# A message layer with features-first edge data, a compared one-hot and a longer software pipeline

**Profile.** The page is one execution under the profiler, slowest core; times in us unless marked ns, Lnnn a source line. Parts: engine busy times, 40 slices in busy tenths (PEclk is TensorE's granted clock), DMA queues, the critical chain, the costliest instruction groups (busy, mean ns, idle before and its releaser), DMA issues. The chain is left out here.

```text
span 2745.1 us, 39401 instructions
## 1 busy us (share of the span) xinstructions
PE 2060.0 (75%) x9903; PEld 1670.0 (61%) x9903; DVE 1612.8 (59%) x4408; ACT 1176.1 (43%) x3337; POOL 1693.0 (62%) x1704
## 2 busy tenths in 40 slices
PE   4547887988776698998993477887898776666097
PEld 2235776877665587887872466776676443444087
DVE  4247978886963234434333455777798665554066
ACT  1256656575621243443431355555565332223054
POOL 3277756665500777777752777777777777777500
PEclk9755555555555799999996555555557676665599
DMA  5765534454300433333322554445442232223265
GB/s 200 279 175 151 149 107 137 121 147 117 114 1 21 116 91 81 100 100 82 102 73 60 154 143 137 140 144 144 138 122 78 86 92 85 84 79 83 69 228 167
DMA packets 244608, 322.35 MB, mean 117 GB/s; under 512 B 105347, under 2 KB 160932, under 8 KB 243046
## 3 DMA queue, kind: packets, MB, share of 16 engines
q0 software_dynamic: 66560, 163.90, 20.9%
q1 hardware_dynamic: 177797, 155.67, 19.2%
HBM read 257.60 MB, written 63.38 MB: 117 GB/s over the span
## 5 line engine op out<-in xcount | busy, mean ns | idle before, releaser
L693 POOL DMA_INDIRECT e_gathered<-rel_src_table,rel_idx x416 | 428.8, 1031 | 250.6 <-issue 196.8
L1319 POOL DMA_INDIRECT e_gathered<-msg_src_table,src_idx x416 | 404.4, 972 | 275.3 <-POOLq L364 148.8
L1868 POOL DMA_INDIRECT e_kv<-kv_table,src_idx x416 | 411.1, 988 | 195.1 <-issue 122.8
L1882 POOL DMA_INDIRECT rows_by_src<-e_kv,e_row x416 | 423.1, 1017 | 132.7 <-issue 118.7
L1956 PE MATMUL e_ps_q<-e_window,e_spread 64*128 64x128 f32 x1664 | 346.5, 377 | 75.6 <-DVE e_kv L2230 34.9
L1956 PEld LDWEIGHTS e_ps_q<-e_window,e_spread 64*128 64x128 f32 x1664 | 305.5, 276 | 149.4 <-issue 139.6
L2091 ACT ACTIVATE e_spread<-e_offsets,e_minus_lane 64x512 f32<-64x512 f32 x208 | 149.1, 717 | 419.0 <-PE e_ps_q L1956 362.7
L751 PE MATMUL e_ps_r<-e_window,e_spread 64*128 64x128 f32 x832 | 209.3, 428 | 109.0 <-DMA e_window<-rel_dst_table 62.7
L751 PEld LDWEIGHTS e_ps_r<-e_window,e_spread 64*128 64x128 f32 x832 | 180.5, 317 | 134.8 <-issue 68.1
L1582 DVE TENSOR_TENSOR e_shifted<-e_ps_m,e_b 128x512 f32<-128x512 f32 x104 | 71.9, 691 | 296.6 <-PE e_ps_m L1417 287.4
L764 PE MATMUL e_ps_a<-e_typed,e_rel 128*128 128x72 f32 x832 | 196.5, 415 | 51.9 <-DVE e_typed L1008 51.6
(11 more groups left out here) (445 smaller groups left out, 4321.7 us busy)
## 6 DMA issues: line engine op xcount, KB each, us to landing
n_rows<-rows_by_src SPq DMA_DIRECT2D x26, 1032.0 KB
e_offsets<-group_offsets SPq DMA_DIRECT2D x208, 128.0 KB
e_keys<-tile_keys SPq DMA_DIRECT2D x104, 128.0 KB
e_window<-rel_dst_table SPq DMA_DIRECT2D x416, 32.0 KB
e_mixed<-in_edge_attr_dram SPq DMA_DIRECT2D x103, 128.0 KB
rel_src_table<-t_up SPq DMA_DIRECT2D x5, 2560.0 KB
e_gathered<-rel_src_table,rel_idx POOLq DMA_INDIRECT x416
e_gathered<-msg_src_table,src_idx POOLq DMA_INDIRECT x416
```

Of the source, the lines that this page charges most:

```text
L693: pool.indirect_dma_start(gathered[:, q % GS, j, :], None, rel_table, bass.IndirectOffsetOnAxis(ap=rel_idx[:, q * J + j:q * J + j + 1], ax ...
L1319: pool.indirect_dma_start(gathered[:, q % GS, j, :], None, msg_table, bass.IndirectOffsetOnAxis(ap=src_idx[:, q * J + j:q * J + j + 1], ax ...
L1868: pool.indirect_dma_start(kv[:, q % RING, j, :], None, kv_table, bass.IndirectOffsetOnAxis(ap=src_idx[:, q * J + j:q * J + j + 1], axis=0) ...
L1882: pool.indirect_dma_start(in_order, bass.IndirectOffsetOnAxis(ap=row[:, q // 2 % RS, q % 2 * J + j:q % 2 * J + j + 1], axis=0), kv[:, slot ...
```

**Timings so far.**

- time, median of 3 executions: 2733.51 us (2733.47 to 2743.6)
- the profiled execution: its time, its span: 2747.23 us, 2745.1 us
- mean granted TensorE clock, share of full speed: 0.676
- busy in the whole span: PE 2060.0, DVE 1612.8, ACT 1176.1, POOL 1693.0 us
- stage of `messages`: GpSimd's first fetch starts, last starts: 892.1 us, 1422.0 us
- first and last product with the fetched rows (L1410) start: 907.9 us, 1437.6 us
- next stage's first fetch starts (L1868): 1491.56 us
- four products with the fetched rows of a tile (L1410): 1.05 us
- window and edge features product (L1405), W2 (L1417), sum by node (L1426) of a tile: 1.02, 1.06, 1.00 us

**Reference program.**

```python
def _L1_gnn_ref(node_states, edge_index, edge_rel_emb, W1, b1, W2, b2, Wn, bn, gamma, beta):
    src, dst = (edge_index[0], edge_index[1])
    m_input = jnp.concatenate([node_states[src], node_states[dst], edge_rel_emb], axis=-1)
    h = jax.nn.relu(m_input @ W1 + b1)
    messages = jax.nn.relu(h @ W2 + b2)
    agg = jax.ops.segment_sum(messages, dst, num_segments=node_states.shape[0])
    updated = node_states + jax.nn.relu(agg @ Wn + bn)
    return _layer_norm(updated, gamma, beta)

x = _layernorm(x + _L1_gnn_ref(x, edge_index, edge_attr_64, ...), axis=-1)
```

**Modification.** The edge features lie in memory features first (64 x 53125) and are loaded straight into the lower half of `rhs`. VectorE makes the upper half, the one-hot with nodes on partitions, by one comparison of a row of offsets, which a DMA repeats on 64 partitions, with the partition's number; the four transposes and ScalarE's copy of every tile are gone. The other one-hot, `picks`, is made as before. `ps_m` and `ps_a` have two PSUM buffers, `shifted` and `message` three, the rings of fetched rows and of sides eight tiles instead of six. The steps of a tile are spread wider: the own-row products come at the tile's own step instead of one later, the sum by node 4 steps later, its addition 5. A node group takes PARTS = 22 steps instead of 13, with a projection every other step, and its first products use `ps_x` in parts of 3 and 2 instead of a buffer of their own in 4 and 1.

```diff
-            GS, WS, HS = 6, 4, 6
+            GS, WS, HS, KS, AS, MS, PM, SS = 8, 4, 8, 3, 2, 3, 2, 2
...
+            L_MARK, L_HIDE, L_SEND, L_BIAS, L_RELU, L_COLLECT, L_ADD = 2, 1, 2, 3, 3, 4, 5
+            UPDATE, FIRST_ROOT, NORM, SECOND_ROOT, AGAIN, TURN = (0, 2), 5, 6, 7, 8, 9
+            PARTS = TURN + 2 * (KN - 1) + 5
...
-            mixed = tmp("mixed", [P, HS, J, REACH + REL])
+            picks = tmp("picks", [P, HS, J, REACH])
...
-            lhs, rhs = tmp("lhs", [P, WS, D]), tmp("rhs", [P, 2, GE])
-            hidden, shifted, message = (tmp(n, [P, 2, J, D]) for n in ("hidden", "shifted", "message"))
-            ps_t, ps_m, ps_a = psum("ps_t", [P, J, P]), psum("ps_m", [P, J, D]), psum("ps_a", [P, REACH])
-            ps_h = [psum(f"ps_h{s}", [P, J, D]) for s in range(2)]
+            lhs, rhs = tmp("lhs", [P, WS, D]), tmp("rhs", [P, HS, GE])
+            offsets, far = tmp("offsets", [REACH, KS, GE]), tmp("far", [REACH, GE])
+            hidden = tmp("hidden", [P, AS, J, D])
+            shifted, message = (tmp(n, [P, MS, J, D]) for n in ("shifted", "message"))
+            ps_h = [psum(f"ps_h{s}", [P, J, D]) for s in range(AS)]
+            ps_m = [psum(f"ps_m{s}", [P, J, D]) for s in range(PM)]
...
-            ps_n, ps_x, ps_r = psum("ps_n", [P, K4, D]), psum("ps_x", [P, K4, D]), psum("ps_r", [P, 512])
+            ps_x, ps_r = psum("ps_x", [P, K4, D]), psum("ps_r", [P, 512])
+            ps_a = [psum(f"ps_a{s}", [P, REACH]) for s in range(SS)]
...
-                    at = max(READY[g] + 5 if early and g < NG - 1 else Q + 4, at + 1)
-                    for part in range(KN + 8):
+                    at = max(READY[g] + L_ADD + 1 if early and g < NG - 1 else Q + L_ADD, at + 1)
+                    for part in range(PARTS):
                         steps[at + part] = (g, part)
-                    at += KN + 7
+                    at += PARTS - 1
...
                     hold(sp, sides_mm, nw * (q - HS + 1))
-                    hold(sp, a_mm, nw * (q - HS + 1))
-                    s = q % HS
-                    if q < Q - 1:
-                        sp.dma_start(mixed[:, s, :, REACH:REACH + REL], edge_attr_64[q * GE:(q + 1) * GE, :].rearrange("(j p) f -> p j f", p=P)).then_inc(attr_in[s], 16)
-                    else:
-                        sp.dma_start(mixed[0:rest, s, full, REACH:REACH + REL], edge_attr_64[E - rest:E, :]).then_inc(tail_in, 16)
-                        sp.wait_ge(tail_in, 16)
-                        sp.dma_start(mixed[:, s, 0:full, REACH:REACH + REL],
-                                     edge_attr_64[q * GE:q * GE + full * P, :].rearrange("(j p) f -> p j f", p=P)).then_inc(attr_in[s], 16)
+                    hold(sp, spread_made, nw * (q - KS + 1))
+                    sp.dma_start(offsets[:, q % KS, :], near_row[q:q + 1, :].broadcast_to([REACH, GE])).then_inc(near_in[q % KS], 16)
+                    n = min(GE, E - q * GE)
+                    sp.dma_start(rhs[REACH:REACH + REL, q % HS, 0:n], edge_attr_64[:, q * GE:q * GE + n]).then_inc(attr_in[q % HS], 16)
...
-                def sides(q):
-                    s, s2 = q % HS, q % 2
-                    pe.wait_ge(attr_in[s], 16 * (q // HS + 1))
-                    pe.wait_ge(marked, q + 1)
-                    hold(pe, h_out, q - 1)
-                    for w in range(nw):
-                        at = nw * q + w
-                        hold(pe, copied, at)
-                        for j in range(J):
-                            if w == 0:
-                                mm = pe.transpose(ps_t[:, j, :], mixed[:, s, j, :], ident[:, :])
-                            else:
-                                mm = pe.transpose(ps_t[0:REACH, j, :], hot[:, w - 1, j, :], ident[:, :])
-                        mm.then_inc(turned, 1)
-                        if nw > 1:
-                            first_layer(q, w)
-
                 def first_layer(q, w):
                     at = nw * q + w
-                    k = P if w == 0 else REACH
+                    k, side = (P, rhs[:, q % HS, :]) if w == 0 else (REACH, far[:, :])
+                    if w == 0:
+                        pe.wait_ge(attr_in[q % HS], 16 * (q // HS + 1))
+                        hold(pe, h_out, q - AS + 1)
                     pe.wait_ge(win_in[at % WS], 16 * (at // WS + 1))
-                    pe.wait_ge(copied, at + 1)
-                    pe.matmul(ps_h[q % 2][:, :, :], lhs[0:k, at % WS, :], rhs[0:k, at % 2, :], start=(w == 0), stop=False, skip_group_check=True).then_inc(sides_mm, 1)
+                    pe.wait_ge(spread_made, at + 1)
+                    pe.matmul(ps_h[q % AS][:, :, :], lhs[0:k, at % WS, :], side, start=(w == 0), stop=False, skip_group_check=True).then_inc(sides_mm, 1)
...
                 def send(q):
                     pe.wait_ge(h_out, q + 1)
-                    hold(pe, biased, q)
+                    hold(pe, biased, q - PM + 1)
                     for j in range(J):
-                        mm = pe.matmul(ps_m[:, j, :], hidden[:, q % 2, j, :], w2[:, :], start=True, stop=True)
+                        mm = pe.matmul(ps_m[q % PM][:, j, :], hidden[:, q % AS, j, :], w2[:, :], start=True, stop=True)
                     mm.then_inc(m_mm, 1)
 
                 def collect(q):
                     pe.wait_ge(m_out, q + 1)
+                    pe.wait_ge(marked, q + 1)
                     for w in range(nw):
-                        hold(pe, added, nw * q + w)
+                        at = nw * q + w
+                        hold(pe, added, at - SS + 1)
                         for j in range(J):
-                            picked = mixed[:, q % HS, j, 0:REACH] if w == 0 else hot[:, w - 1, j, :]
-                            mm = pe.matmul(ps_a[:, :], message[:, q % 2, j, :], picked, start=(j == 0), stop=(j == J - 1))
+                            picked = picks[:, q % HS, j, :] if w == 0 else hot[:, w - 1, j, :]
+                            mm = pe.matmul(ps_a[at % SS][:, :], message[:, q % MS, j, :], picked, start=(j == 0), stop=(j == J - 1))
                         mm.then_inc(a_mm, 1)
...
-                    for k in range(K4 * half, KN if half else K4):
-                        mm = pe.matmul(ps_n[:, k % K4, :], of_nodes(agg1, g, k), wn[:, :], start=True, stop=True)
+                    hold(pe, xt_ready, KN * g)
+                    if g == 0:
+                        pe.wait_ge(w_out, 2)
+                    for k in range(NT * half, KN if half else NT):
+                        mm = pe.matmul(ps_x[:, k % NT, :], of_nodes(agg1, g, k), wn[:, :], start=True, stop=True)
                     mm.then_inc(n_mm, 1)
...
-                        if 0 <= t - 1 < Q:
-                            first_layer(t - 1, 0)
-                            own(t - 1)
                         if t < Q:
-                            sides(t)
-                        if 0 <= t - 2 < Q:
-                            send(t - 2)
-                        if 0 <= t - 3 < Q:
-                            collect(t - 3)
+                            first_layer(t, 0)
+                            own(t)
+                        if 0 <= t - L_SEND < Q:
+                            send(t - L_SEND)
+                        if 0 <= t - L_COLLECT < Q:
+                            collect(t - L_COLLECT)
...
-                    if part < 2:
-                        update(g, part)
-                    if 6 <= part < KN + 6:
-                        turn(KN * g + part - 6)
-                    if 7 <= part < KN + 7:
-                        project(KN * g + part - 7)
+                    if part in UPDATE:
+                        update(g, UPDATE.index(part))
+                    k, odd = divmod(part - TURN, 2)
+                    if odd == 0 and 1 <= k <= KN:
+                        project(KN * g + k - 1)
+                    if odd == 0 and 0 <= k < KN:
+                        turn(KN * g + k)
...
-                def copy(q, w):
-                    at = nw * q + w
-                    k = P if w == 0 else REACH
-                    act.wait_ge(turned, at + 1)
-                    hold(act, sides_mm, at - 1)
-                    act.copy(rhs[0:k, at % 2, :], ps_t[0:k, :, :].rearrange("k j e -> k (j e)")).then_inc(copied, 1)
-
                 def hide(q):
                     act.wait_ge(h_mm, q + 1)
-                    hold(act, m_mm, q - 1)
-                    act.activation(hidden[:, q % 2, :, :], ps_h[q % 2][:, :, :], ACT.Relu, bias=b1[:, 0:1]).then_inc(h_out, 1)
+                    hold(act, m_mm, q - AS + 1)
+                    act.activation(hidden[:, q % AS, :, :], ps_h[q % AS][:, :, :], ACT.Relu, bias=b1[:, 0:1]).then_inc(h_out, 1)
 
                 def send(q):
                     act.wait_ge(biased, q + 1)
-                    hold(act, a_mm, nw * (q - 1))
-                    act.activation(message[:, q % 2, :, :], shifted[:, q % 2, :, :], ACT.Relu).then_inc(m_out, 1)
+                    hold(act, a_mm, nw * (q - MS + 1))
```

(148 more changed lines are left out.)

**After the run.** Change in run time: +0.21%.

The changed kernel takes 2741.94 us (median), the kernel before 2736.34 us in the same comparison: ratio 1.0021, 95% interval 1.0014 to 1.0028, so 5.6 us slower. The profiled executions alone (span 2743.0 us after, 2745.1 us before) would say the opposite; single executions spread by 6 to 7 us to either side of the median, so the medians carry the total and the traces only the places.

The account below looks back on a forecast made before the run. The prediction took GpSimd's fetches to bound the stage, with only its end on the path: 2733.5 us plus 4 us for a later last node group gave 2738 us, between 2724 and 2750, within 0.5% at 0.78.

Parts of the forecast that it names:

- the schedule of the node groups: End of the message stage: five projections on steps 105 to 113, behind the last tile's 103, about 18 us from 1431.
- The fetches set the pace: Message stage: bounded by GpSimd's 416 fetches, one every 1.27 us, 0.97 us of fetch and 0.3 us of issue.
- The sum: Whole kernel: 2733.5 us before plus 4 us for the later last node group, 2738 us.
- a term that the sum put at nothing: Fetches in the message stage: the change touches neither their number nor their form.
- the forecast of +4 us: End of the message stage: the last node group begins at about 1448 us, some 4 us later; its own chain stays.
- TensorE catches up at the end: End of the message stage: without transposes TensorE keeps up, last own-row product ending at about 1427, 11 us earlier.
- that the comparison on VectorE doesn't slow GpSimd: Message stage: one added comparison per tile should not slow GpSimd, which issued 40 and 39 fetches in 50 us.

**Why the prediction was right, and what in it was not.**

- **The main cause is the schedule of the node groups, as forecast.** The prediction said that the group before the last would have its five projections (the products that make the next stage's tables) on TensorE behind the last tile's own-row products (those with the fetched rows), and that the last group would wait for them in program order. A group's edges are 21 tiles and a quarter, and its update now takes 22 steps instead of 13, so each group also pushes the next: the projections fall on steps 105 to 113, before on 98 to 102, and the last tile's step is 103. The last group begins 27.6 us after the last fetch starts, before 21.8. With the old pace put back alone the changed kernel took 2732.9 us, 0.998 of the kernel before (0.9963 to 0.9998) instead of 1.0021, and the last group began 16.3 us after the last fetch started. With the new pace alone the kernel before took 2744.95 us, 1.0029 of itself (1.0015 to 1.0044), as much as the whole change within the intervals.
- **The fetches set the pace, as said.** The 416 fetches take 526 us from the first start to the last, before 530. With 65 us of transposes and 60 us of copies gone, TensorE only waits longer for rows (68.4 instead of 5.6 us). With a quarter of the fetches left out the saving shows: 2658 us with the change, 2725 without, one execution each. In the kernel before TensorE was closer behind than its busy time told: leaving out the fetches gave 10 us there, where 40 were expected, and GpSimd then waited 105 us for it.
- **The sum came out with the help of two errors that nearly cancel.** It had the projections start at 1431 us, 9 us after the start of the last fetch, and follow one another every 3.56 us, and so the last group at 1448, 26 us after it. Measured: the projections start 11.9 us after it, because three more products by W2 and three sums by node stand before the first, and then come every 3.2 to 4.1 us, 15.7 us for the five instead of 18; the last group starts 27.6 us after it. The forecast was 2738 us, measured 2741.9, inside the range. The median of the kernel before moved from 2733.5 to 2736.3 with more executions, which is most of what is left.
- **The traces account for less than the medians.** From the stage's first fetch to the next stage's first, the trace after is only 1.0 us longer than the one before, because its fetches take 3.7 us less, a term that the sum put at nothing. Against the changed kernel at the old pace the same stretch is 10.8 us longer, and there the ratios agree (11 us). So the forecast of +4 us met the measured +5.6 with terms that the single trace of the kernel before does not confirm to the microsecond.
- **TensorE catches up at the end, but not only for the reason given.** The prediction had the last own-row products come 11 us earlier because the transposes are gone. They do (they start at 1423.3 instead of 1436.9 us), but with the new pace alone and all transposes in place they start at 1426.1 us, and with the old pace and no transposes at 1425.5. Either is enough.
- **What failed: that the comparison on VectorE doesn't slow GpSimd.** It rested on the number of fetches in two stretches of 50 us, 40 and 39, and one fetch more or less is 2.5%, too coarse a count. With a second comparison per tile and nothing else, the fetches take 7.7 us longer in sum (408.5 instead of 400.8) and the ratio goes from 1.0021 to 1.0067. The error did no harm, because another delay shrank. In the changed kernel 43 fetches take over 1 us, before 56. Those of them that overlap the new comparison are 32 and take 5.1 us beyond the median in sum; those that overlap the comparison for the other one-hot went from 46 with 9.0 us to 17 with 2.8, since fetches begin during it 29 times instead of 63. (Some overlap both.) That the two comparisons' places in VectorE's order make this difference is argued from these counts; no run isolates it.
- **What stays open:** what the kernel would gain without the single new comparison. All that the 416 fetches of the changed kernel take beyond their median of 0.944 us is 8.4 us, so the fetches can give back no more, and by the overlaps it is about 5 at most.

**What to carry to other kernels.**

Work taken from an engine that is not the bound pays only at the ends, where a stage drains, that is, works off its last tiles; so look there first, and at what a longer schedule pushes behind the last tile. A schedule's last groups should be packed even where the middle is spread: here the pace in the drain decided the sign, +0.21% against -0.2% (-0.37 to -0.02%). How much an engine off the bound has in reserve is told by taking work from the bound, not by its busy share. And when a stage ends earlier or later, compare the whole stretch from its first fetch to the next stage's first, not only the part behind the last fetch: here the one says 1.0 us and the other 5.8.

**What the runs showed of the hardware.**

A comparison on VectorE with its inputs in SBUF that is running when one of GpSimd's indirect fetches begins holds the fetch up until the comparison ends. In the kernel before (timeline; the fetch that begins during the comparison from SBUF takes 1.17 us, the one beside the addition from PSUM 0.94):

```profile
1122.10 0.94 POOL L1319 DMA_INDIRECT e_gathered<-msg_src_table,src_idx  x1 [0.30 <-issue]
1122.17 0.69 DVE L1582 TENSOR_TENSOR e_shifted<-e_ps_m,e_b 128x512 f32<-128x512 f32 x1 [2.31 <-issue]
...
1123.28 0.42 DVE L1577 TENSOR_TENSOR e_mixed<-e_steps_down,minus_near_t 128x256 f32<-128x256 f32 x1
...
1123.35 1.17 POOL L1319 DMA_INDIRECT e_gathered<-msg_src_table,src_idx  x1 [0.30 <-issue]
...
1124.83 0.94 POOL L1319 DMA_INDIRECT e_gathered<-msg_src_table,src_idx  x1 [0.30 <-issue]
```

Here the comparison has 0.35 us to run when the fetch begins, and the fetch takes 0.23 us more. Over the stage before, 63 fetches begin during this comparison (two inputs in SBUF, L1577). The 44 with more than 0.15 us of it left all take over 1 us, each longer than the median by the time left less 0.12 to 0.13 us; none of the 18 with less than 0.13 us left is longer, nor is the one that begins 0.02 us after the comparison. In the changed kernel 31 of the 39 that begin 0.03 us or more into one of its two comparisons (L1557, L1564), with more than 0.15 us of it left, follow the same sum to within 0.02 us. Of the 38 that begin during the addition with an input in PSUM (L1582) one takes over 1 us, and there a comparison starts 0.20 us into the fetch. Of the 163 that overlap no VectorE instruction none does, and in the changed kernel none of 149. With the comparison into `rhs` made twice per tile, 81 fetches instead of 43 take over 1 us.

The Trainium skill, "SBUF — State Buffer", section "Who interferes with whom", lets VectorE and GpSimd share a pair of ports: a single-source operation such as `tensor_scalar` that runs in a two-port mode shuts GpSimd out of it for the whole instruction when it was issued first. One with two inputs in SBUF contends, by the same section of the Trainium skill, only with GpSimd's reads of SBUF. The traces agree that a fetch waits for the end of such an instruction, the `tensor_tensor` of the kernel before included, and that one reading PSUM does not hold it up. That section of the Trainium skill also infers that a `tensor_tensor` does not stall GpSimd's DMAs; the 44 of 63 fetches here say otherwise for indirect ones, and the measurement decides. Whether the fetch's reads or its writes are what waits, no run here shows.
